# Projection and context attention as one stage, with the later chunks' work inside the attention blocks

## The edit

`phase_projection` and `phase_cross` become one `phase_context`. Only chunk 0 goes through projection and normalisation ahead of the first score. The work of chunks 1 to 3 is cut into six items each (two transposes of the attention output, two products with `w_out` of two blocks each, two transposes of the normalised chunk), all through one spare PSUM bank, and an item pair is put into block i: the first behind the first of the block's four score chunks, the second behind the last. Of four blocks, three carry a pair; in the three of kind "proj" VectorE also takes the chunk's statistics and normalises it. The hardware loops are written out. The bias of GpSimd is added chunk by chunk behind the normalisation; the weights of `w_out` lie in buffers that the later steps use.

```diff
+        ITEMS = [("attn", 0), ("attn", 1), ("proj", 0), ("proj", 1), ("norm", 0), ("norm", 1)]
+        HEAD = (4, 5, 0, 1, 6, 7)
+        def bank_of(c, j):
+            return banks[:, HEAD[j] if c == 0 else SPARE, :]
+        def coming(i):
+            c, j = i // BPC + 1, (0, 2, None, 4)[i % BPC]
+            return (c, j) if c < NC and j is not None else None
...
         @block.gpsimd
             pool.wait_ge(b_in, 16)
-            for b in range(NB):
-                pool.tensor_tensor(keep["x1"][:, b, :], keep["x1"][:, b, :], keep["bias_f"][:, :], ALU.add).then_inc(xb_done, 1)
+            for c in range(NC):
+                pool.wait_ge(ln.done, (c + 1) * BPC)
+                for b in range(c * BPC, (c + 1) * BPC):
+                    pool.tensor_tensor(x1[:, b, :], x1[:, b, :], keep["bias_f"][:, :], ALU.add).then_inc(xb_done, 1)
...
         @block.vector
+            def read_item(c, j):
+                kind, k = ITEMS[j]
+                bank = bank_of(c, j)
+                if kind == "attn":
+                    dve.wait_ge(attn_high, c * KD + k + 1)
+                    dve.tensor_tensor(al[:, k, :], bank, ah[:, k, :], ALU.subtract).then_inc(item_read, 1)
+                elif kind == "norm":
+                    dve.wait_ge(norm_high, c * KD + k + 1)
+                    dve.tensor_tensor(cl[:, k, tokens(c)], bank, ch[:, k, tokens(c)], ALU.subtract).then_inc(item_read, 1)
+                else:
+                    dve.wait_ge(item_ready, number(c, j) + 1)
+                    own = slice(c * BPC + 2 * k, c * BPC + 2 * k + 2)
+                    dve.tensor_tensor(x1[:, own, :], bank.rearrange("p (b d) -> p b d", b=2), x1[:, own, :], ALU.add).then_inc(item_read, 1)
...
+            def between(i, last):
+                maximum(i)
+                item = coming(i)
+                if item:
+                    if i == 0:
+                        read_item(*item)
+                    read_item(item[0], item[1] + 1)
+                if item and ITEMS[item[1]][0] == "proj":
+                    statistics(item[0])
+                if not last:
+                    weigh(i + 1)
+                context_term(i)
+                if item and ITEMS[item[1]][0] == "proj":
+                    ln.apply(dve, x1, cn, item[0])
...
+            between(0, False)
+            for i in range(1, NB):
+                item = coming(i)
+                low(i - 1, (0, 1))
+                if item:
+                    read_item(*item)
+                low(i - 1, (2, 3))
+                between(i, i == NB - 1)
                 normalise(i - 1)
...
         @block.scalar
+            act.activation(qh[:, :, :], w[:, :, :], ACT.Copy).then_inc(q_high, 1)
+            read_item(1, 0)
             exponent(0)
+            read_item(1, 1)
+            for i in range(1, NB):
+                item = coming(i)
+                high(i - 1, (0, 1))
+                if item:
+                    read_item(*item)
+                high(i - 1, (2, 3))
+                if item:
+                    read_item(item[0], item[1] + 1)
+                exponent(i)
+                if item and ITEMS[item[1]][0] == "proj":
+                    ln.root(act, item[0])
...
         @block.tensor
+            for j in range(len(ITEMS)):
+                make_item(0, j)
             for chunk in range(4):
-                score(0, chunk, first=True)
-            pe.wait_ge(ctx_low, 1)
-            with pe.Fori(1, NB) as i:
+                score(0, chunk)
+            make_item(1, 0)
+            make_item(1, 1)
+            for i in range(1, NB):
+                item = coming(i)
                 turn(i - 1, 0)
                 turn(i - 1, 1)
                 score(i, 0)
+                if item:
+                    make_item(*item)
                 turn(i - 1, 2)
                 score(i, 1)
                 turn(i - 1, 3)
                 score(i, 2)
                 score(i, 3)
+                if item:
+                    make_item(item[0], item[1] + 1)
                 attend(i - 1)
```

More of the change, by code:

```diff
@@ L56 @@
 NEGBIG = -1e30
-FREE = 1
 def tokens(c):
@@ L817, in _, with phase_context @@
                     split_maxima(what, item[2])
-def phase_projection(nc, io, keep):
+def phase_context(nc, io, keep):
     x1, cn, cT, ch, cl = (keep[n] for n in ("x1", "cn", "cT", "ch", "cl"))
[L826 to L929, removed]
@@ L932, in phase_cross @@
-def phase_cross(nc, io, keep):
-    cT = keep["cT"]
-    with Phase(nc, "cross") as ph:
+    with Phase(nc, "context") as ph:
         qTh, qTl, qh, ql = (keep[n] for n in ("qTh", "qTl", "qh", "ql"))
@@ L948, in phase_cross @@
         pTh, pTl = ph.sb("pTh", [P, LB, P], F32R), ph.sb("pTl", [P, LB, P], F32R)
+        wo = prob[:, 0:KD * D].rearrange("p (k d) -> p k d", k=KD)
+        woh, wol = wh[:, 2 * KD:3 * KD, :], wl[:, 2 * KD:3 * KD, :]
+        ah, al = (a[:, 0:2 * KD, :].rearrange("p b d -> p (b d)").rearrange("p (k t) -> p k t", k=KD) for a in (wh, wl))
+        ln = LayerNorm(ph, "ln")
         banks = ph.ps("banks", [P, 8, CH])
-        S, R, O = 0, 4, 6
+        S, R, O, SPARE = 0, 4, 6, 7
+        HEAD = (4, 5, 0, 1, 6, 7)
         GROUPS = [list(range(t, min(t + 4, LB))) for t in range(0, LB, 4)]
@@ L953, in phase_cross @@
         rows = lambda t: P if t < LB - 1 else LLAST
[L954 to L957, removed]
-        block = ph.stack.enter_context(nc.Block())
+        ITEMS = [("attn", 0), ("attn", 1), ("proj", 0), ("proj", 1), ("norm", 0), ("norm", 1)]
@@ new lines, in phase_context @@
+        in_, w_in, b_in, wo_in, wcol_in, q_in, wo_high, wo_low, q_high, q_low, item_ready, item_read, attn_high, norm_high, o_added, dots, \
+            xb_done, split_s, split_done, cw_s, cw_ready, s_ready, nm_ready, exp_done, turned, high_done, low_done, o_ready, r_ready, \
+            o_done = map(ph.sem, (
+                "in", "w_in", "b_in", "wo_in", "wcol_in", "q_in", "wo_high", "wo_low", "q_high", "q_low", "item_ready", "item_read",
+                "attn_high", "norm_high", "o_added", "dots", "xb_done", "split_s", "split_done", "cw_s", "cw_ready", "s_ready", "nm_ready",
+                "exp_done", "turned", "high_done", "low_done", "o_ready", "r_ready", "o_done"))
@@ L960, in _, with number @@
+        block = ph.stack.enter_context(nc.Block())
+        def number(c, j):
+            return len(ITEMS) * c + j
+        def bank_of(c, j):
[3 more added lines that the diff above has]
+            return (c, j) if c < NC and j is not None else None
         @block.sync
         def _(sp):
+            sp.dma_start(wo, io["woutT"].rearrange("(k p) f -> p k f", p=P)).then_inc(wo_in, 16)
+            sp.dma_start(wcol[:, 0, :], io["w_cq"]).then_inc(wcol_in, 16)
+            sp.dma_start(wcol[:, 1, :], io["w_q"]).then_inc(wcol_in, 16)
+            sp.dma_start(w[:, :, :], io["ctx"].rearrange("(b p) d -> p b d", p=P)).then_inc(q_in, 16)
@@ L962, in _ @@
             sp.dma_start(wc[:, :], io["w_c"].partition_broadcast(P)).then_inc(in_, 16)
             sp.dma_start(keep["bias_f"][:, :], io["b_l"].partition_broadcast(P)).then_inc(b_in, 16)
-            sp.wait_ge(ctx_low, 1)
-            sp.dma_start(w[:, 0:4 * KD, :], io["wlT"].rearrange("(k p) f -> p k f", p=P)).then_inc(w_in, 16)
             for n, name in enumerate(("b_c", "b_q", "b_cq")):
@@ L968, in _ @@
             sp.dma_start(keep["ones"][:, :], io["ones"]).then_inc(w_in, 16)
+            sp.wait_ge(q_low, 1)
+            sp.dma_start(w[:, 0:4 * KD, :], io["wlT"].rearrange("(k p) f -> p k f", p=P)).then_inc(w_in, 16)
         @block.gpsimd
@@ L972, in _ @@
             pool.wait_ge(b_in, 16)
-            for b in range(NB):
-                pool.tensor_tensor(keep["x1"][:, b, :], keep["x1"][:, b, :], keep["bias_f"][:, :], ALU.add).then_inc(xb_done, 1)
+            for c in range(NC):
+                pool.wait_ge(ln.done, (c + 1) * BPC)
+                for b in range(c * BPC, (c + 1) * BPC):
+                    pool.tensor_tensor(x1[:, b, :], x1[:, b, :], keep["bias_f"][:, :], ALU.add).then_inc(xb_done, 1)
             pool.wait_ge(w_in, 80)
+            pool.wait_ge(item_ready, number(NC - 1, 4))
             pool.tensor_copy(wh[:, KD:3 * KD, :], w[:, KD:3 * KD, :]).then_inc(split_s, 1)
@@ L983, in _, with statistics, weigh @@
         def _(dve):
-            def weigh(i, first=False):
+            def read_item(c, j):
[11 more added lines that the diff above has]
+                    dve.tensor_tensor(x1[:, own, :], bank.rearrange("p (b d) -> p b d", b=2), x1[:, own, :], ALU.add).then_inc(item_read, 1)
+            def statistics(c):
+                dve.wait_ge(item_read, number(c, 4))
+                ln.collect(dve, x1, c)
+            def weigh(i):
                 for k in range(KD):
-                    dve.tensor_scalar(cw[:, k, :], cT[:, k, at(i * P, P)], wcol[:, 0, k:k + 1], wcol[:, 1, k:k + 1],
+                    dve.tensor_scalar(cw[:, k, :], cT[:, k, i * P:(i + 1) * P], wcol[:, 0, k:k + 1], wcol[:, 1, k:k + 1],
```

(135 more changed lines are left out.)

## The computation

```python
x = x + attention(layernorm(x)) @ w_out.T + b_out        # the projection
c = layernorm(x)                                         # 2048 x 256
s = einsum('cd,qd,d->cq', c, q, w_cq) + b_cq \
    + (c @ w_c + b_c)[:, None] + (q @ w_q + b_q)[None, :]
a = softmax(s, axis=q)                                   # q: the context, 1601 x 256
c2q = a @ q
...                                                      # fused with c, b_l, W_l, then the experts
```

## Baseline

| | us |
|---|---|
| median of three runs | 1189.58 |
| lowest and highest | 1188.97, 1193.0 |
| the profiled execution's own time | 1192.41 |
| its span in the profile | 1190.3 |
| TensorE matmul busy in the span | 1073.5 (90%) |
| VectorE busy | 773.6 (65%) |
| ScalarE busy | 681.7 (57%) |
| GpSimd busy | 256.2 (22%) |
| mean granted clock of TensorE | 0.929 of full speed |

### One profiled run, no edit

The page is one execution under the profiler, slowest core; times in us unless marked ns, Lnnn a source line. Parts: engine busy times, 40 slices in busy tenths (PEclk is TensorE's granted clock), DMA queues, the critical chain, the costliest instruction groups (busy, mean ns, idle before and its releaser), DMA issues. The chain is left out here.

```text
span 1190.3 us, 18311 instructions
## 1 busy us (share of the span) xinstructions
PE 1073.5 (90%) x6617; PEld 620.2 (52%) x6617; DVE 773.6 (65%) x1755; ACT 681.7 (57%) x831; POOL 256.2 (22%) x301
## 2 busy tenths in 40 slices
PE   6889999999999999876799999795599999999997
PEld 4554443443444344346699999694344444444443
DVE  5669899888888887518666565474546455464443
ACT  4641367667776777655233333232377878778873
POOL 0001010010110113520600000222634334334343
PEclk9976699999999999878899999797699999989998
DMA  3000000000000110020100000004356555556442
GB/s 108 1 14 1 1 1 1 2 1 2 1 2 24 50 58 2 3 67 1 47 0 0 0 0 0 11 1 103 80 131 143 117 114 142 123 115 153 107 107 71
DMA packets 24571, 56.71 MB, mean 48 GB/s; under 512 B 4942, under 2 KB 15822, under 8 KB 20302
## 3 DMA queue, kind: packets, MB, share of 16 engines
q1 hardware_dynamic: 24496, 55.74, 19.3%
HBM read 46.02 MB, written 3.15 MB: 41 GB/s over the span
## 5 line engine op out<-in xcount | busy, mean ns | idle before, releaser
L738 ACT ACTIVATE att_prob<-att_banks 128x1024 f32<-128x1024 f32 (+3 forms) x320 | 270.8, 897 | 164.9 <-PE att_banks L696 163.9
L1569 ACT ACTIVATE ffn_hid<-ffn_banks 128x1024 f32<-128x1024 f32 x256 | 244.2, 1027 | 76.8 <-PE ffn_banks L1522 76.8
L764 DVE TENSOR_REDUCE att_pmax<-att_banks 128x1 f32<-128x512 f32 x384 | 242.5, 684 | 27.1 <-PE att_banks L674 26.1
L674 PE MATMUL att_banks<-keep_kst,keep_qst 62*128 62x512 f32 (+3 forms) x640 | 218.1, 480 | 11.5 <-DVE att_pmax L768 3.8
L674 PEld LDWEIGHTS att_banks<-keep_kst,keep_qst 62*128 62x128 f32 x640 | 101.8, 197 | 178.3 <-DVE att_pmax L764 107.1
L1522 PE MATMUL ffn_banks<-ffn_stack,keep_w 98*128 98x512 f32 x512 | 160.1, 433 | 21.5 <-issue 10.8
L1667 DVE SCALAR_TENSOR_TENSOR keep_v<-ffn_banks,keep_b,keep_attn 128x512 f32<-128x512 f32 x128 | 95.9, 750 | 126.6 <-PE ffn_banks L1530 112.0
L1487 POOL TENSOR_TENSOR keep_v<-keep_v 128x512 f32<-128x512 f32 x96 | 129.0, 1344 | 197.4 <-DVE keep_v L1667 193.7
L710 PE MATMUL att_banks<-att_prob,keep_vh 128*32 128x512 f32 (+3 forms) x1280 | 154.3, 557 | 0.4 <-ACT att_osb L746 0.4
L696 PE MATMUL att_banks<-keep_qst,keep_kst 64*128 64x512 f32 (+3 forms) x640 | 148.4, 406 | 5.7 <-ACT att_prob L738 5.1
L1522 PEld LDWEIGHTS ffn_banks<-ffn_stack,keep_w 98*128 98x128 f32 x512 | 90.0, 196 | 115.7 <-ACT ffn_hid L1569 84.2
(11 more groups left out here) (226 smaller groups left out, 1518.4 us busy)
## 6 DMA issues: line engine op xcount, KB each, us to landing
keep_attn<-scratch_gates SPq DMA_DIRECT2D x128, 256.0 KB, 4.6
ffn_stack<-ffn_th SPq DMA_DIRECT2D x32, 128.0 KB, 4.6
keep_attn<-in_x SPq DMA_DIRECT2D x4, 512.0 KB, 7.5
keep_x<-in_x SPq DMA_DIRECT2D x1, 2048.0 KB, 8.5
ffn_stack<-ffn_tl SPq DMA_DIRECT2D x16, 128.0 KB, 5.4
out<-keep_x SPq DMA_DIRECT2D x4, 512.0 KB, 6.3
keep_wf<-in_ctx SPq DMA_DIRECT2D x1, 1664.0 KB, 7.8
keep_qT<-in_ctxT SPq DMA_DIRECT2D x1, 1602.0 KB, 6.6
```

Source lines behind the costliest of these rows:

```text
L674: return pe.matmul(banks[:, bank, 0:width], qst[qc][rows, at(query(g, h, qb * P), P)], kst[c][rows, at(key(g, h, 0), width)], start=True, ...
L738: act.activation(prob[:, k % plan.SLOTS, heads, off:CH], banks[:, 2 * pair:2 * pair + 2, off:CH], ACT.Exp, scale=SCALE).then_inc(exp_done, 1)
L764: return dve.tensor_reduce(out, banks[:, bank, 0:width], AX.X, ALU.max)
L1569: act.activation(hid[:, first:first + len(own), :], banks[:, A + UB * (j % AS):A + UB * (j % AS) + len(own), :], ACT.Gelu).then_inc(gelu_d ...
```

## Timing with the edit

About level: a run takes 0.26% less time than it did.

| | before | after |
|---|---|---|
| median, 20 runs each | 1192.58 us | 1189.84 us |
| lowest and highest | 1188.97, 1197.75 | 1186.58, 1192.93 |
| ratio, 95% interval | | 0.9974 [0.9962, 0.9985] |
| profiled execution, own time and span | 1192.41, 1190.3 | 1187.67, 1185.6 |
| TensorE matmul busy | 1073.5 us | 1068.9 us |

The kernel became faster by 0.26%, with the interval from 0.15% to 0.38%: 3.1 us of 1192.6. The median of before is 3 us above that of the first three runs, so the ratio, and not 1189.84 against 1189.58, tells what the change did.

A forecast was written before the change was run, and what follows sets the result against it. It took VectorE and ScalarE to hold up the projection and TensorE to limit the attention blocks. Terms -20.5 + 0.5 + 14.7 + 3.3 = -2.0 us gave 1187.6 us, range 1181 to 1196 us.

The forecast's parts named there:

- Gain in front: Ahead of the first score: only chunk 0 remains there, shortening 41.5 us to some 21 us, a gain of about 20.5 us.
- works little: In the old projection stage: TensorE has little work and waits for VectorE and ScalarE, so latency can be removed; no separate size.
- the chain of chunk 0: Ahead of the first score: chunk 0's transposes through first weighting, followed by the durations of before, take some 21 us.
- The first blocks: At block 1: the second item's low part holds up VectorE's weighting, giving back about 0.5 us.
- TensorE's work in the blocks: In the context attention blocks: three chunks' transposes and products take 15.9 us, 1.2 us within a wait; cost 14.7 us.
- the prediction's main idea: In the context attention blocks: TensorE is the limit, so every matmul moved there is paid in full; cost 14.7 us.
- Waits in the projecting blocks: In blocks that project: VectorE's added work makes the next block's low part about 1.1 us late, three times, 3.3 us.
- The way to slower: In nine item-carrying blocks: TensorE waits 2 to 3 us each, clock drops, near 1200 us; slower by over 0.3%: chance 0.22.

## Review

### Why the prediction was right in sign and size, and which of its terms were not

**The main cause.** The gain is a trade of latency in front against TensorE time in the attention blocks. Taking three chunks' projection and normalisation away from in front of the first score made that score come 21.4 us earlier (20.05 us for 41.49 us behind the first transposes). Their work in the attention blocks, where TensorE was already busy without a gap, cost 14.6 us from block 1's exponential to block 15's, and 4.7 us more went between the first score and block 1's exponential, 1.3 us of it to a table load and the rest to their work, a wait and a lower clock. The sum is 2.2 us by the traces; the kernel's time fell by 3.1 us (0.26%, interval 0.15% to 0.38%). By the traces a chunk costs 6.6 to 7.2 us in front, where VectorE and ScalarE set the pace (one chunk added there: kernel slower by 0.56%, 6.7 us), and 5.6 us in a steady stretch of the blocks. The kernels' times do not show this order: one chunk added in the blocks made the changed kernel slower by 8.6 us, uncertain by 2.5 us, of which the trace puts about 6.4 us in the blocks that carried it and the one behind. Writing the hardware loops out alone changed nothing (1.0009 [0.9991, 1.0026]).

**Gain in front: forecast 20.5 us, measured 21.4 us.** That TensorE "works little" in the old projection was too strong, for it was busy for 25.62 of the 41.49 us; but the chain of chunk 0 (transposes, products, statistics, normalisation, transposes, weighting), followed by the durations of before, was a fair model. It even ran at a lower granted clock than before: 0.64 in 526 to 546 us, where it had been 0.74, with TensorE busy for 9.71 us in place of 15.84 us.

**The first blocks: forecast 0.5 us given back. This step failed.** From the first score to that of block 1 it is 14.43 us after and 11.68 us before, 2.75 us more. The 0.5 us that was forecast is in it: VectorE weighted block 1 behind the second item's low part, and TensorE waited 0.54 us for it. What the prediction left out, without a reason, is the rest. 1.28 us is ScalarE's load of the exponential's table. Before, it was done in idle time, ahead of the first score (timeline of ScalarE before):

```profile
566.52 1.28 ACT L1048 ACT_TABLE_LOAD   x1 [1.01 <-PEq L110]
```

After, it started at 557.02 us, when the first maximum had ended. With the table loaded early 1.27 us went out of that stretch, so it was on the path. The kernel's time did not show it (0.9972 for 0.9974, uncertain by 2 us), and by the trace 0.6 us of it were lost again, as the clock came back later. "ScalarE: Activation LUTs" of the Trainium skill, section "What ACT_TABLE_LOAD costs", gives about 1283 ns for the load, and a drain of about 1380 ns beside it for each switch; the trace agrees on the load (1.28 us), and shows the exponential 0.01 us behind it, and loading early brought the exponential 1.28 us nearer to the maximum, so no drain was paid on the path here. Another 0.5 us lie in block 0's scores (6.9 us for 6.4 us), of which more ran at the lower clock, and the remaining 0.5 us mostly in the transposes ahead of the wait, whose tail no longer runs beside the next product.

**TensorE's work in the blocks: forecast 14.7 us, measured about 13.7 us.** The 72 products come to 8.6 us at 0.12 us each, as forecast. Four transposes cost 0.43 us in the sum of a block and not the 0.60 us of their busy time, which overlaps the next product; ten such groups make 4.3 us, and the other two lie in TensorE's wait behind the first score, as forecast. Some 0.7 us more is left over, most of it in block 1, where the clock came back 3.3 us behind the first score and not 1.8 us as before. That this work is paid in full was the prediction's main idea, and it held where the work was added: a chunk's steady cost of 5.6 us is 4.6 us of its TensorE work and 1.0 us of the wait below. Taking it out again does not give all of it back: in a variant of the changed kernel that normalises later in VectorE's order, leaving out 60 of the 72 products (50 of them behind block 1's exponential, 6.0 us) made that stretch 4.1 us shorter. The first item of a block gave back 1.19 of its 1.2 us, the second only 0.53, where TensorE then waited 0.33 us for VectorE's low part.

**Waits in the projecting blocks: forecast 3 x 1.1 us, measured 3 x 0.96 us.** The prediction had TensorE wait because VectorE normalises a projecting block's chunk ahead of the next block's low parts. Where and why was right: with the normalisation moved behind these low parts the wait ahead of the third group of transposes was gone. Of these 2.9 us the stage kept only 1.35 us, as GpSimd's work met VectorE's weighting in block 11 instead.

**The way to slower** (waits in nine blocks, and a clock that drops behind them) did not come about: TensorE waited behind three projecting blocks, 0.8 us by the profile each, and the granted clock stayed 1.00 from 606 to 744 us.

The errors (0.9 us too little gained in front, 2.3 us too little lost up to block 1's first score, 1.5 us too much charged behind it) nearly cancel: forecast -2.0 us, -2.2 us by the trace. The forecast of the sum was better than its terms, and that is luck. The size is also less sure than it looks: the gain of 3.1 us has an interval of 1.8 to 4.5 us, and the prediction had given nearly equal chances to a gain over 0.3% (0.40) and to a change within it (0.38).

### What to carry to other kernels

Moving work from a latency-bound stage into one in which an engine is busy without a gap is a trade of two prices, per unit of work: read the first from the spacing of the units in the old stage (here 6.6 to 7.2 us), the second from the full engine's own time for it (here 5.6 us with the wait, by the trace). Where they lie this near each other, 21 us of shortened latency make 2 to 3 us of kernel time, and three waits of 1 us each weigh as much as the gain, a table load of 1.3 us that slips onto the path nearly half of it. Differences of this size are read from the traces, for the kernels' times here were uncertain by 1.3 to 4 us. When steps are merged, look at each engine's side work (table loads, GpSimd's splits) for what it now lies beside.

### What the runs showed of the hardware

- VectorE's passes stretch beside GpSimd's. With the normalisation moved behind the low parts, the weighting's cast took 1.01 us and its subtraction 2.54 us while GpSimd split weights, against 0.29 and 0.43 us for the same steps in the changed kernel, for block 1. "SBUF — State Buffer" of the Trainium skill, section "Who interferes with whom", says that a VectorE instruction with two SBUF inputs contends with a GpSimd instruction that reads SBUF; this trace agrees for the subtraction. A reduction with its source in PSUM took 1.81 us beside GpSimd's bias additions, and 1.83 us elsewhere.
- The automatic table load came ahead of the wait in some places and behind it in others: in the changed kernel the one at 557.02 us started only with the end of the maximum, the one at 582.74 us in idle time, 3.5 us ahead of its exponential. What decides that was not tried.
- How long the granted clock stayed low behind a pause differed between the traces, by up to 1.3 us of this stage's time. In the changed kernel TensorE was idle for 4.57 us and for 2.80 us, with 1.97 us of transposes between, ahead of the first score; the score began at a granted clock of 0.50, with 0.43 us between products of 512 columns, and came to 0.23 us only at 552.4 us, 4.3 us later. Before, that took 3.1 us. Behind block 1's first score it took 3.3 us in the changed kernel, 4.6 us with the exponential's table loaded early, and about 6 us with a fifth chunk's items in the last blocks, a kernel whose code in these first blocks is that of the changed one.
